# Causal mask of the first rotary attention added by VectorE in the score banks, second turned half copied by ScalarE

**Trace summary.** How to read it: one execution, slowest core, us unless ns; L and a number is a source line. 1 busy time by engine, 2 the same in 40 slices (tenths; PEclk the granted TensorE clock), 3 DMA queues, 4 the chain that set the end, 5 groups by cost and what they waited for, 6 DMA issues and landing times. The chain is left out here.

```text
span 2530.1 us, 52114 instructions
## 1 busy us (share of the span) xinstructions
PE 2224.8 (88%) x16110; PEld 1882.2 (74%) x16110; DVE 1889.4 (75%) x4920; ACT 1685.3 (67%) x5927; POOL 883.9 (35%) x1046
## 2 busy tenths in 40 slices
PE   2459999997899999996499984999999989999987
PEld 1238998996677777774299973788888779999965
DVE  5947888886677777775877764899999837777744
ACT  4558888986566666665077763888888846666631
POOL 1335555652222222223155534555555201111100
PEclk9569999998999999998599996999999989999988
DMA  6130010000000000001377763111111010000000
GB/s 229 37 128 11 15 17 15 15 12 0 1 1 0 0 0 0 0 0 63 112 261 250 246 181 83 18 19 19 19 19 17 0 44 8 6 6 6 4 1 33
DMA packets 63469, 119.83 MB, mean 47 GB/s; under 512 B 9692, under 2 KB 50920, under 8 KB 61224
## 3 DMA queue, kind: packets, MB, share of 16 engines
q0 software_dynamic: 25680, 63.84, 9.9%
q1 hardware_dynamic: 37720, 55.17, 6.2%
HBM read 100.70 MB, written 18.28 MB: 47 GB/s over the span
## 5 line engine op out<-in xcount | busy, mean ns | idle before, releaser
L1071 ACT ACTIVATE p<-bank,nm 128x128 f32<-128x128 f32 x896 | 320.3, 388 | 73.4 <-DVE nm L1244 73.4
L1395 POOL TENSOR_TENSOR work<-work 128x512 f32<-128x512 f32 x128 | 162.4, 1268 | 520.7 <-DVE work L1224 520.7
L146 PE MATMUL bank<-weights_b_r,qko_r 128*128 128x256 f32 x1792 | 288.7, 289 | 0.0
L146 PEld LDWEIGHTS bank<-weights_b_r,qko_r 128*128 128x128 f32 x1792 | 242.3, 192 | 15.7 <-issue 15.3
L146 PE MATMUL bank<-weights_a_r,qko_r 128*128 128x256 f32 x1280 | 235.6, 307 | 1.4 <-DVE qko_r L1238 1.4
L146 PE MATMUL bank<-weights_a_r,xT_hi 128*128 128x512 f32 (+1 forms) x512 | 205.2, 401 | 9.3 <-DVE xT_lo L1172 4.0
L1244 DVE TENSOR_REDUCE nm<-bank 128x4 f32<-128x512 f32 x256 | 165.0, 686 | 62.9 <-PE bank L928 62.9
L1071 ACT ACTIVATION_READ_ACCUMULATOR p<-bank,nm 128x1 f32 x896 | 203.8, 227 | 0.0
L146 PE MATMUL bank<-weights_b_r,xT_hi 128*128 128x256 f32 (+1 forms) x640 | 192.7, 338 | 0.7 <-ACT qko L1060 0.7
L146 PEld LDWEIGHTS bank<-weights_a_r,qko_r 128*128 128x128 f32 x1280 | 180.1, 191 | 17.2 <-issue 15.1
L928 PEld LDWEIGHTS bank<-qko 64*128 64x128 f32 x2048 | 124.6, 188 | 52.9 <-issue 52.2
(11 more groups left out here) (496 smaller groups left out, 6632.2 us busy)
## 6 DMA issues: line engine op xcount, KB each, us to landing
moe_out<-work SPq DMA_DIRECT2D x47, 256.0 KB, 2.6
weights_b<-l0a_wg_in SPq DMA_DIRECT2D x1, 2304.0 KB, 10.9
X<-x_in SPq DMA_DIRECT2D x1, 2048.0 KB, 18.0
weights_a<-l0x_wq_in SPq DMA_DIRECT2D x1, 2048.0 KB, 12.5
weights_a<-l0x_wo_in SPq DMA_DIRECT2D x2, 1024.0 KB, 19.3
weights_b<-l0f_wq_in SPq DMA_DIRECT2D x1, 2048.0 KB, 8.1
weights_a<-l0f_wo_in SPq DMA_DIRECT2D x1, 2048.0 KB, 14.1
moe_rows<-X SPq DMA_DIRECT2D x4, 512.0 KB, 3.0
```

Source lines behind the costliest of these rows:

```text
L146: mm = nc.tensor.matmul(out, x, y, start=(first and n == 0), stop=(last and n == len(ops) - 1), **kw)
L1071: e = nc.scalar.activation(p_buf(h, a)[:, b, :], PSs[a][:, b * P:(b + 1) * P], ACT.Exp, bias=B.nm[:, j:j + 1], accum_out=B.sums[:, h, j:j ...
L1395: nc.gpsimd.tensor_tensor(B.qr[:, :], B.t1[:, :], B.t2[:, :], ALU.add).then_inc(q_roped.sem, 1)
```

**Timings so far.**

| what | value |
|---|---|
| median of three runs | 2530.05 us |
| profiled execution | 2531.9 us, span 2530.1 us |
| busy over the span | PE 88%, PEld 74%, DVE 75%, ACT 67%, POOL 35% |
| mask products of this attention | 128, from 635.6 to 1151.2 us |
| busy in 900 to 1000 us | PE 100.00, PEld 78.96, DVE 73.87, ACT 65.03, POOL 27.65 us; granted clock 1.00 |
| largest waits in 700 to 1100 us | POOL for the rotation 251.7 us; DVE L1221 for PE 59.5; ACT L1071 for the maxima 46.1; DVE L1244 for the scores 25.3 |
| waits of TensorE's loads there | L944 for the copied half (L1289) 8.0 us in 50; L956 for the division (L1253) 2.8 us in 12 |

**Computes.**

```python
def _L0_ffn_ref(x, ln_w, ff_ln_w, wq, wk, wv, wo, wg, w1, w3, w2):   # x: (16, 128, 256)
    h = _rms(x, ln_w)
    q = (h @ wq).reshape(B, S, 32, 64)
    k = (h @ wk).reshape(B, S, 8, 64)
    v = (h @ wv).reshape(B, S, 8, 64)
    q, k = _rope(q, k)
    k = jnp.repeat(k, 4, axis=2)
    v = jnp.repeat(v, 4, axis=2)
    scores = jnp.einsum('bqhd,bkhd->bhqk', q, k) / np.float32(np.sqrt(64))
    causal = jnp.tril(jnp.ones((S, S), bool))
    scores = jnp.where(causal[None, None], scores, jnp.float32(-1e+30))
    attn = jax.nn.softmax(scores, -1)
    o = jnp.einsum('bhqk,bkhd->bqhd', attn, v).reshape(B, S, 32 * 64)
    x = x + o @ wo
    ...
```

**Modification.** With `diff` false the mask products are gone: the first score product of each block of a bank starts it afresh. VectorE adds the mask into each score bank before it takes the maxima, and waits for that addition. The copy of the second turned half moves from VectorE, where it stood behind the maxima, to ScalarE, where it stands ahead of the exponentials. The division waits for the division before it, in this attention only.

```diff
--- before.py
+++ after.py
@@ -854,6 +854,7 @@
     halves = 1 if diff else 2
     kw = P if diff else 2 * P
     hd = P if diff else 64
+    masked = coef
     lag = 6 if diff else 5
     G = T * N
     loaded = chip.loaded[L.name]
@@ -918,7 +919,8 @@
                     for a in range(2):
                         if on(3):
                             pe.wait_ge(*exped(2 * (s - 3) + 1 + a))
-                        nc.tensor.matmul(PSs[a][:, :], ident_b[:, :], mask[:, :], start=True, stop=False, skip_group_check=True)
+                        if diff:
+                            nc.tensor.matmul(PSs[a][:, :], ident_b[:, :], mask[:, :], start=True, stop=False, skip_group_check=True)
                     pe.wait_ge(*kT_ready(s - 1))
                     pe.wait_ge(*qT_ready(s - 1))
                     for b in range(4):
@@ -926,8 +928,8 @@
                         for a in range(2):
                             lo, hi = 64 * a, 64 * a + 64
                             mm = nc.tensor.matmul(PSs[a][:, b * P:(b + 1) * P], B.qT[lo:hi, h % 2, b * P:(b + 1) * P],
-                                                  B.kT[lo:hi, h % 2, k * P:(k + 1) * P], start=False, stop=(b == 3),
-                                                  skip_group_check=True)
+                                                  B.kT[lo:hi, h % 2, k * P:(k + 1) * P], start=not diff,
+                                                  stop=(b == 3 or not diff), skip_group_check=True)
                             if b == 3:
                                 mm.then_inc(scored.sem, 1)
 
@@ -1109,6 +1111,9 @@
                     copy_oT(s, g, 5)
                 if on(1):
                     copy_v(s, g)
+                if not diff and on(4):
+                    act.wait_ge(*p_turned(2 * (s - 4) + 2))
+                    nc.scalar.activation(B.pT[:, 1, :], PPT[:, :], ACT.Copy).then_inc(pT_ready.sem, 1)
                 if on(2):
                     exponentials(s, g, on)
                 if on(1) and not (diff and on(2)):
@@ -1241,12 +1246,17 @@
             def maxima(s):
                 for a in range(2):
                     dve.wait_ge(*scored(2 * (s - 2) + 1 + a))
+                    if not diff:
+                        nc.vector.tensor_tensor(PSs[a][:, :], PSs[a][:, :], mask[:, :], ALU.add).then_inc(masked.sem, 1)
+                        dve.wait_ge(*masked(2 * (s - 2) + 1 + a))
                     nc.vector.tensor_reduce(B.nm[:, 4 * a:4 * a + 4], PSs[a][:, :].rearrange("p (b k) -> p b k", b=4),
                                             AX.X, ALU.max, negate=True).then_inc(nmax.sem, 1)
 
-            def divide(s, g):
+            def divide(s, g, on):
                 h = (g - 3) % N
                 dve.wait_ge(*exped(2 * (s - 3) + 2))
+                if on(4):
+                    dve.wait_ge(*p_ready(s - 3))
                 nc.vector.reciprocal(B.rs[:, 0:8], B.sums[:, h, 0:8]).then_inc(sums_inv.sem, 1)
                 dve.wait_ge(*sums_inv(s - 2))
                 pn = B.p[:, h % 2, :, :].rearrange("p a (b k) -> p (a b) k", b=4)
@@ -1284,9 +1294,6 @@
                 s = i * N + g
                 if on(2):
                     maxima(s)
-                if not diff and on(4):
-                    dve.wait_ge(*p_turned(2 * (s - 4) + 2))
-                    nc.vector.tensor_copy(B.pT[:, 1, :], PPT[:, :]).then_inc(pT_ready.sem, 1)
                 if on(4) and g == 0:
                     low_xT(i)
                 if diff:
@@ -1310,7 +1317,7 @@
                         new_x(i + 1)
                 else:
                     if on(3):
-                        divide(s, g)
+                        divide(s, g, on)
                     if on(4):
                         low_oT(s, g, 4)
                     if on(5) and g == 0:
@@ -1431,7 +1438,7 @@
                      chip.kept: T + 1, res_ready: T, ln_mean: T, ln_sq: T, ln_var: T, ln_rstd: T,
                      u_ready: G, relued: G, coef: G, coef2: G, div_ready: 2 * G, chip.folded: 1})
     else:
-        made.update({x_sq: T + 1, x_ms: T + 1, x_rs: T + 1})
+        made.update({x_sq: T + 1, x_ms: T + 1, x_rs: T + 1, masked: 2 * G})
     for signal, k in made.items():
         signal.passed(k)
 
```

**After the run.** Change in run time: +0.58%.

The kernel after takes 2544.88 us (median of 5 runs, 2539.84 to 2545.58) against 2529.63 us of the kernel before, measured beside it: ratio 1.0058, 95% interval 1.0043 to 1.0072. It is slower by about 15 us, inside the range given and 6 us above the 2539 us forecast.

A forecast was written before the change was run, and what follows sets the result against it. TensorE was taken to bound the first rotary attention; a path 0.84 us longer cancels the 0.54 us saved, the mean step goes from 8.05 to about 8.2 us, +10 us over 64 steps: 2539 us, range 2526 to 2552.

The forecast's parts named there:

- the correction of the turned x: In every fourth step, ahead of the division on VectorE: forecast to add about 0.45 us, where it was mostly hidden.
- TensorE bounds the stage: First rotary attention, 64 steps of 8.00 us: TensorE busy throughout, VectorE at 74% and ScalarE at 65%.
- it would come to wait for the division: First half's turn waits for the division, slack 0.3 us: turn and projection start about 0.5 us later, cancelling 0.54 us.
- the path grows by 0.84 us: VectorE, scores to end of division: two additions of 0.72 us each, less a copy of about 0.60 us.
- removing the mask products: TensorE loses two mask products: up to 0.54 us a step, 34 us in all, if nothing else ends later.
- The mean step: Mean over the attention's steps: about 8.2 us after the change against 8.05 us before.
- The sum of 10 us: Forecast growth of the attention over 64 steps, from the mean step rising from 8.05 to about 8.2 us.
- the moved copy costs nothing: ScalarE's added copy, 0.64 us, comes while it would wait for the maxima; attended products get their half sooner.
- The way to the other side: Additions overlap more with maxima, division stays within slack, most of 0.54 us kept: 2505 us; faster, chance 0.12.

**Why the prediction was right, and by how much its terms were off.**

The main cause: VectorE's additions lie on the path that TensorE waits for, and they lengthen it past TensorE's slack. The division of the probabilities now ends 5.32 us after the scores start, 4.44 us before the change, and TensorE idles 0.38 us in a plain step (0.33 and 0.50 us in the first step of a tile) until it may go on. In three steps of four this only gives back what the removed mask products had taken; these steps grew by 0.04 to 0.05 us. The loss of 11.6 us in the stage comes mostly from the first step of each tile, which grew by 0.42 us and in which the correction of the turned x also sits ahead of the division, and from the first four steps of the stage, 3.4 us together. With all additions kept and only the first half of the division released on its own, the kernel took 2515.22 us in place of 2544.88 us. With the mask of one bank left out it took 2510.57 us, with both left out 2502.67 us.

- That TensorE bounds the stage, and that it would come to wait for the division: right. Between 700 and 1100 us its loads had waited 2.8 us in 12 steps; they came to wait 31.7 us in 49 steps, and its products 20.1 us.
- That the path grows by 0.84 us, two additions of 0.72 us less a copy of 0.60: right within 0.04 us. An addition took 0.73 us from start to the start of its maximum, and the path grew by 5.32 - 4.44 = 0.88 us. The Trainium skill, page "VectorE: DVE Perf Modes", section "The TRN2 errata", gives 691 ns for an fp32 addition of 512 elements; the trace's 0.69 us, bank to bank with a bf16 mask, agrees.
- That removing the mask products takes up to 0.54 us a step off TensorE: too large, by 0.10 us. It was read from the start of the first mask product to the start of the scores. But the scores start 0.66 us after the last projection product with the masks between them (901.19 to 901.85) and 0.21 us after it without (890.24 to 890.45), so 0.45 us goes. Between two kernels that both have the moved copy, one with the mask products and one with no mask at all, the plain step fell from 7.97 to 7.53 us, 0.44 us. At 0.54 us the gain would have been 34 us over 64 steps; at 0.44 us it is 28, and the two kernels' medians lie 25.6 us apart (2528.23 and 2502.67 us).
- The mean step: 8.2 us was forecast and 8.24 us measured (32.97 us in four), but it stood against a mean before of 8.05 us where the trace has 8.10 (32.41 us in four). The correction of the turned x was forecast to add 0.45 us to every fourth step, where it had mostly been hidden: right. That step is 0.51 us over the plain one after it (8.58 against 8.07 us) and was 0.14 us over it (8.16 against 8.02 us). The sum of 10 us was taken over all 64 steps; 59 of them gave 8.2 us.
- Missed: the first steps of the stage, 3.4 us. VectorE splits the weights there and goes without a pause from the last split to the first division, and the copy that pays for a part of the additions does not exist yet. The first division came 2.7 us later after the first rotation than before: 1.46 us by the two additions right ahead of it, 0.7 us while VectorE waited longer for TensorE, and 0.55 us ahead of any addition, at a lower granted clock of TensorE (0.66 against 0.83), for a reason that is not shown. The steps and the start make up the 11.6 us by which the stage grew; the medians differ by 15 us, the profiled executions by 13.5 us, and where the medians' other 3 to 4 us lie is not shown. So the forecast's 9 us was short by the start and by that rest.
- That the moved copy costs nothing: right. With the copy alone on ScalarE and the masks left on TensorE the kernel took 2528.23 us against 2529.14 us, ratio 0.9997 (0.9988 to 1.0007). With the additions but the copy left on VectorE it took 2599.84 us, since TensorE then stood 1.42 us a step ahead of the attended products.
- The way to the other side, additions that overlap more with the maxima, did not come: each maximum waits until its addition is written. The gain in it was real, though, and needed only a division released in halves: with it, and all additions kept, the kernel took 2515.22 us, 14 us less than the kernel before.

**What to carry to other kernels.**

Moving work from the busiest engine to one with idle time pays only as far as the receiver's path back to the busiest engine has slack: here the division ended 0.3 us before TensorE took it up, and two operations of 0.69 us overran that while VectorE was 74% busy. Find the wait that the moved work will sit ahead of, and see whether its producer can release the part that is needed first. Price a removed operation as the difference of two periods, look at each kind of step, as one in four can carry the loss, and look at the fill of the pipeline by itself, as the offsets that hold in the steady steps may not exist there.

**What the runs showed of the hardware.**

The wait of one VectorE operation for the one before it has a price of its own: from addition to dependent maximum 0.73 us passed (903.57 to 904.30), from maximum to the next, independent addition 0.61 us (904.30 to 904.91), at the same duration of 0.69 us. The rotation's product of the same shape is followed by an independent one after 0.61 us too (901.84 to 902.45). That is 0.12 us a wait, two in each step. The Trainium skill, page "VectorE: DVE Perf Modes", section "The DRAIN you can't avoid", says that the next operation waits until the pipe is empty and that one that is not held starts earlier; the 0.61 us between starts, 0.08 us less than the duration, agrees with the latter.

TensorE kept its clock in this stage though it came to idle in every step: it was granted 1.00 (2.4 GHz) between 700 and 1100 us in the kernels before and after, at 100 and at 94 us busy of 100, and also with the additions and the copy both on VectorE, at 84 us busy of 100, where it stood 1.42 us in each step of 9 us.
